# Seven fields of a DLRM tower fetched row by row on SyncE, and table splits by way of PSUM, on one Trainium2 core

## The chip, the cores and the metric

The kernel runs on one core of a Trainium2 chip. The metric is the device time of one execution in microseconds. A profile is one further execution, recorded by the hardware profiler; its times are those of the rows below. PE is TensorE, DVE is VectorE, ACT is ScalarE, POOL is GpSimd and SP is SyncE.

## What is computed

For 2048 samples with 32 categorical fields each, the embedding row (256 floats) of each field's id is taken from the field's table (1000, 1250 or 12500 rows). All 496 dot products of two different fields of a sample, with 16 dense values, form a row of 512 features, which goes through a three-layer tower:

```
e = jnp.stack([tbl_0[ids[:, 0]], ..., tbl_31[ids[:, 31]]], axis=1)   # 2048 x 32 x 256
dots = jnp.einsum('bnd,bmd->bnm', e, e)
z = dots[:, iu, ju]                       # the 496 pairs i < j
h = jnp.concatenate([z, dense_ctx], axis=1)
h = jnp.maximum(h @ W_top1 + b_top1, 0.0) # 512 -> 512
h = jnp.maximum(h @ W_top2 + b_top2, 0.0) # 512 -> 256
y = h @ W_top3                            # 256 -> 1
```

## The kernel before

The samples are worked in 16 tiles of 128. In each tile the fields reach TensorE in one of two ways.

*Gathered fields* (27 of 32, 28 in the last tile): GpSimd issues one indirect DMA per field, which brings 128 rows of 1 KB into a slot of `rows` (L347). Fields are grouped into eight units of three or four, `c0` to `c7`; the buffer holds seven units (`ROWS`). In all there are 15 x 27 + 28 = 433 gathers. TensorE turns a unit (L365, two 128x128 transposes per field).

*Looked-up fields* (five tables of 1000 rows, four in the last tile): the table stays in SBUF as three bf16 parts whose sum is the float32 value, 125 partitions x 8 rows each. A look-up `l0` to `l4` is 48 matmuls of a part with a one-hot matrix (L378), summed in PSUM. VectorE makes the one-hots (L508, eight operations for a field and tile) from ids that SyncE loads for each tile (`hot_ids`, L293).

Both end in a slot of a ring of two PSUM buffers (`ring_ps`, `RING` = 2). VectorE copies the first 128 dimensions and ScalarE the other 128 of each use to `turned` (L499), and TensorE can write a slot again only when both have moved its previous content. Then `d0` to `d7` form the dot products (L398), VectorE transposes them (`squares`, L529) and picks pairs with ScalarE (L282), `f` transposes the features (L410), `1.0` to `1.3` and `2.0`, `2.1` are the layers (L419, L431). The tower of a tile runs two periods late, the dots one.

The order on TensorE, VectorE and ScalarE is one list per period, written by hand (`schedule`). A middle period and the last one:

```
order = ("c0 d0 f l0 c1 d1 1.0 1.1 d2 c2 l1 d3 c3 1.2 1.3 d4 c4 l2 d5 c5 2.0 2.1 d6 "
         "c6 l3 d7 c7 l4")
order = ("c0 d0 f l0 d1 1.0 d2 l1 1.1 d3 c1 l2 1.2 d4 l3 1.3 d5 d6 2.0 c2 d7 2.1 c3 f+ d0+ 1.0+ 1.1+ "
         "d1+ c4 1.2+ 1.3+ d2+ c5 d3+ 2.0+ 2.1+ d4+ c6 d5+ c7")
```

Tile 0 has its own: `c0 c1 c2 c3 c4 l0 c5 l1 c6 l2 c7 l3 l4`. The five tables are split during it, table 0 first of all and tables 1 to 4 right after the moves of c0, c2, c4 and c5 (`SPLIT_AFTER`), on ScalarE and VectorE in their program order. The split of a table works on halves of 1024 columns: ScalarE casts the half to bf16 (L593), VectorE subtracts the part from the loaded values (L515), ScalarE casts the rest (L596), VectorE subtracts again and writes the third part (L518). All its operands are in SBUF. The loaded tables lie in the buffer that tile 1's `turned` uses, so tile 1's first move waits for all splits.

SyncE's queue holds the loads of ids, tables and weights, then, tile by tile, a wait for the one-hots and the load of the hot ids of the tile after next, and the store of the result.

Of the kernel before, what the change touches and what calls it, by code (L numbers as in the profile page):

```python
# [12 lines left out]
P = 128  # L13
# [16 lines left out]

def hots(t, n_tiles):


    return HOT - 1 if t == n_tiles - 1 else HOT


def schedule(t, n_tiles):
# [18 lines left out]
    late = {"c": 0, "l": 0, "d": 1, "f": 2, "1": 2, "2": 2}  # L56
# [3 lines left out]
def units(t, n_tiles, n_fields):  # L60
# [41 lines left out]

def in_quarters(x):
# [6 lines left out]
def lay_out_ids(ids, fields):  # L110


    of_tile = ids[:, fields].reshape(-1, P, len(fields))
    gathered = of_tile.copy()
    h = hots(len(of_tile) - 1, len(of_tile))
    gathered[-1, :, h:] = in_quarters(of_tile[-1, :, h:])
    gathered = gathered.transpose(1, 0, 2).reshape(-1, P)
    looked_up = of_tile[:, :, :HOT].transpose(0, 2, 1).reshape(-1, P)
    return np.ascontiguousarray(np.concatenate([gathered, looked_up]), dtype=np.int32)


def first_rows(_, table_rows, fields):
# [5 lines left out]
    last[:, HOT - 1:] = in_quarters(begin[:, HOT - 1:])  # L128
# [3 lines left out]
def dlrm_tower(nc, dense, ids, starts, table, table_rows, fields, w1, b1, w2, b2, w3, out):  # L132
# [15 lines left out]
    VH = VC // 2  # L148
    DG = SQ // 8
    assert N == SQ and DC == 2 and ND == HALF and H1 == HIDDEN and VP * VC == V and VC % 2 == 0  # L150
# [3 lines left out]
    uses = [(t, kind, k) for period in range(TILES) for kind, k, t in schedule(period, TILES) if kind in "cl"]  # L154
    use_no = {use: n for n, use in enumerate(uses)}
    units_of = [units(t, TILES, N) for t in range(TILES)]
    cold = [(t, k) for t in range(TILES) for k in range(UNITS)]
    cold_no = {unit: n for n, unit in enumerate(cold)}
    assert all(max(map(len, of_tile)) <= FG and of_tile[-1][-1] == N - 1 for of_tile in units_of)
    assert sorted(uses) == sorted([(t, "c", k) for t, k in cold]  # L160
                                  + [(t, "l", k) for t in range(TILES) for k in range(hots(t, TILES))])
# [8 lines left out]
    def uses_until(t, quarter):  # L170
# [3 lines left out]
        return 1 + max(use_no[use] for use in uses if use[0] == t and (use[1] == "l" or use[2] < many))  # L174
# [6 lines left out]
    with ExitStack() as ctx:  # L181
# [11 lines left out]
        rows = [sb(f"rows{r}", [P, FG, D]) for r in range(ROWS)]  # L193
        turned = [sb(f"turned{u}", [P, DC, P, N]) for u in range(2)]
# [23 lines left out]
        ring_ps = [psum(f"ring_ps{k}", [P, DC, FG, P]) for k in range(RING)]  # L218
        dots_ps = psum("dots_ps", [P, SQ, N])
# [18 lines left out]
        parts_made_act = sem("parts_made_act")  # L238
        parts_made_dve = sem("parts_made_dve")
        hot_ids_landed = [sem(f"hot_ids_landed{u}") for u in range(2)]  # L240
        one_hot_made = sem("one_hot_made")
        rows_landed = [sem(f"rows_landed{r}") for r in range(ROWS)]
        ring_ready = sem("ring_ready")
# [22 lines left out]
        def halves(x):  # L266


            return [x[:, u * VH:(u + 1) * VH, :] for u in range(2)]

        def part(k, j):


            return halves(parts[:, k, j, :, :])
# [13 lines left out]
        ids_hot = ids[n_rows:, :].rearrange("(t h) s -> t (h s)", h=HOT)  # L288

        @block.sync  # L290
        def _(sp):
            def load_hot_ids(t):
                sp.dma_start(hot_ids[t % 2][:].rearrange("p h s -> p (h s)"),  # L293
                             ids_hot[t:t + 1, :].to_broadcast([P, HOT * P])).then_inc(hot_ids_landed[t % 2], 16)

            def load_table(j):
                if j >= LOADED:

                    sp.wait_ge(parts_made_dve, 4 * (j + 1 - LOADED))
# [5 lines left out]

# [364 lines left out]
```

## Time and profile before

| | |
|---|---|
| Median of three runs | 590.15 us (588.84 to 591.08) |
| Profiled execution | 590.6 us, of which the span from the first to the last instruction is 588.5 us |
| TensorE busy | 534.4 us (91%) |
| GpSimd busy | 423.2 us (72%) |
| VectorE busy | 293.4 us (50%) |
| ScalarE busy | 161.2 us (27%) |
| DMA queue of the gathers | 34.2% of 16 engines |

Busy time is the time in which an instruction of the engine ran; register work, waits and the issue of DMAs by SyncE aren't counted. The rows further down give start and length in microseconds from the start of the span, the engine, the line, the operation, and in brackets the idle time before it with what ended it.

### The profile page before, as it was taken

The page shows a single profiled execution, that of the slowest core. Times are in us where ns is not written, and L with a number is a line of the kernel's source. Part 1 is how long each engine was busy: PE and PEld are TensorE (multiplying, and loading weights), DVE is VectorE, ACT ScalarE, POOL GpSimd, SP SyncE. Part 2 cuts the span into 40 slices and gives each one's busy share as a digit, 9 for nine tenths or more (in the row PEclk, how much of TensorE's full clock was granted, in tenths as well). Part 3 has the DMA queues.
Part 4 walks back from the last instruction along what each step waited for, and adds up shares of the span by engine and source line. Part 5 has one row for each costly group of instructions (what it writes and reads, how often), then busy time and mean ns, then how long its engine had stood idle before and what let it go on. Part 6 is the DMA issues. An engine that isn't in the chain of part 4 may idle for free.

```text
span 588.5 us, 29291 instructions
## 1 busy us (share of the span) xinstructions
PE 534.4 (91%) x13555; PEld 495.3 (84%) x13555; DVE 293.4 (50%) x945; ACT 161.2 (27%) x324; POOL 423.2 (72%) x440
## 2 busy tenths in 40 slices
PE   0356999999999999999999999998999999999996
PEld 0346888999999998999899898988989998899885
DVE  3768564463636545463745446364454635451222
ACT  3364123232222222222222222221222222221221
POOL 6878777777777777777777777777777777777700
PEclk9998999999999999999999999999999999999998
DMA  8994434343343434343343434344343433333300
GB/s 208 271 280 134 132 105 128 109 125 112 106 130 109 132 105 130 111 128 106 110 126 109 130 104 132 106 112 127 107 128 111 130 106 109 108 105 110 109 5 3
DMA packets 29742, 71.29 MB, mean 121 GB/s; under 512 B 10049, under 2 KB 10449, under 8 KB 29621
## 3 DMA queue, kind: packets, MB, share of 16 engines
q0 software_dynamic: 20784, 56.78, 34.2%
q1 hardware_dynamic: 8837, 12.64, 7.5%
q8 instruction: 107, 1.75, 1.2%
q14 instruction: 14, 0.11, 0.1%
HBM read 69.38 MB, written 0.01 MB: 118 GB/s over the span
## 4 chain that ended last, share of the span: by engine, by line
PE 66%; POOL 15%; DMA 9%; issue 6%; DVE 4%; ACT 1%; SPq 0%; POOLq 0%
PE ring_ps L378 24%; POOL rows L347 15%; PE dots_ps L398 14%; PE ring_ps L365 14%; DMA rows<-in_table,ids_all 8%; PE feat_ps L419 8%; PE hid_ps L431 3%; DVE one_hot L508 1%; DVE turned L515 1%; PE feat_ps L410 1%; DVE squares L529 1%; DVE parts L518 1%; PE ring_ps L449 0%; PE dots_ps L449 0%; DVE turned L499 0%
## 5 line engine op out<-in xcount | busy, mean ns | idle before, releaser
L347 POOL DMA_INDIRECT rows<-in_table,ids_all x433 | 422.4, 975 | 133.8 <-issue 120.4
L378 PE MATMUL ring_ps<-one_hot,parts 125*128 125x128 bf16 x3792 | 227.7, 221 | 6.7 <-DVE turned L499 6.7
L378 PEld LDWEIGHTS ring_ps<-one_hot,parts 125*128 125x128 bf16 x3792 | 221.0, 99 | 8.5 <-issue 7.6
L499 DVE COPY turned<-ring_ps 128x128 f32<-128x128 f32 (+2 forms) x207 | 108.7, 531 | 188.6 <-PE ring_ps L365 105.2
L499 ACT COPY turned<-ring_ps 128x128 f32<-128x128 f32 (+2 forms) x207 | 107.6, 522 | 336.3 <-PE ring_ps L365 184.2
L365 PE MATMUL ring_ps<-ident,rows 128*128 128x128 f32 x866 | 125.0, 286 | 39.1 <-DMA rows<-in_table,ids_all 38.5
L508 DVE TENSOR_SCALAR one_hot<-hot_ids,row_no 125x128 bf16<-125x128 int32 (+1 forms) x600 | 128.1, 299 | 61.5 <-PE ring_ps L378 61.5
L365 PEld LDWEIGHTS ring_ps<-ident,rows 128*128 128x128 f32 x866 | 95.7, 144 | 47.9 <-DMA rows<-in_table,ids_all 27.9
L398 PEld LDWEIGHTS dots_ps<-turned 128*32 128x32 f32 x8192 | 91.4, 110 | 25.9 <-issue 11.7
L398 PE MATMUL dots_ps<-turned 128*32 128x32 f32 x8192 | 110.5, 200 | 2.5 <-ACT turned L499 1.2
L419 PE MATMUL feat_ps<-feats,w_sb 128*128 128x128 f32 x480 | 60.5, 279 | 0.0
L419 PEld LDWEIGHTS feat_ps<-feats,w_sb 128*128 128x128 f32 x480 | 56.1, 192 | 0.7
L431 PE MATMUL hid_ps<-w_sb,hid 128*128 128x256 f32 x120 | 28.9, 382 | 0.0
L431 PEld LDWEIGHTS hid_ps<-w_sb,hid 128*128 128x128 f32 x120 | 21.5, 190 | 2.4
L611 ACT ACTIVATE hid<-feat_ps,b_sb 128x128 f32<-128x128 f32 x60 | 17.2, 368 | 18.7 <-PE feat_ps L419 18.7
L529 DVE STREAM_TRANSPOSE squares<-dots_ps 128x512 f32<-128x512 f32 x32 | 20.9, 692 | 2.6 <-PE dots_ps L398 2.6
L545 DVE TENSOR_TENSOR hid_ps<-hid_ps,b_sb 128x256 f32<-128x256 f32 x16 | 6.9, 432 | 24.3 <-PE hid_ps L431 17.3
L282 ACT COPY picked<-squares 128x240 f32<-128x240 f32 x16 | 6.5, 405 | 40.2 <-DVE squares L529 40.2
L515 DVE TENSOR_TENSOR turned<-turned,parts 125x1024 f32<-125x1024 f32 x10 | 11.8, 1224 | 11.3 <-ACT parts L593 11.3
L518 DVE TENSOR_TENSOR parts<-turned,parts 125x1024 bf16<-125x1024 f32 x10 | 12.0, 1240 | 0.0
L593 ACT CAST parts<-turned 125x1024 bf16<-125x1024 f32 x10 | 9.9, 1043 | 7.2 <-DMA turned<-in_table 7.2
L606 ACT COPY feats<-feat_ps 128x512 f32<-128x512 f32 x15 | 8.8, 586 | 10.4 <-PE feat_ps L410 10.4
(34 smaller groups left out, 64.6 us busy)
## 6 DMA issues: line engine op xcount, KB each, us to landing
rows<-in_table,ids_all POOLq DMA_INDIRECT x433
hot_ids<-in_ids SPq DMA_DIRECT2D x16, 320.0 KB, 4.0
turned<-in_table SPq DMA_DIRECT2D x5, 896.0 KB
w_sb<-in_W_top SPq DMA_DIRECT2D x1, 1024.0 KB
turned<-in_table SPq DMA_DIRECT2D x5, 104.0 KB
w_sb<-in_W_top SPq DMA_DIRECT2D x1, 512.0 KB
ids_all<-in_ids SPq DMA_DIRECT2D x1, 240.0 KB, 13.3
dense_sb<-in_dense_ctx SPq DMA_DIRECT2D x1, 128.0 KB, 19.6
```

Of the source, the lines that this page charges most:

```text
L347: pool.indirect_dma_start(rows[n % ROWS][:, a, :], None, table, bass.IndirectOffsetOnAxis(ap=ids_all[:, t, f:f + 1], axis=0),).then_inc(ro ...
L365: last = pe.transpose(ring_ps[use % RING][:, c, a, :], rows[n % ROWS][:, a, c * P:(c + 1) * P], ident[:])
L378: last = pe.matmul(ring_ps[use % RING][:, c, 0, :], parts[:, x, h, v, c * P:(c + 1) * P], one_hot[:, v, h, :], start=(v == 0 and x == 0), ...
L398: last = pe.matmul(dots_ps[q * SQ:(q + 1) * SQ, g, :], x, x, start=(c == 0), stop=(c == DC - 1))
L419: last = pe.matmul(hid1_ps[:, m, :], w1_sb[:, c, m * P:(m + 1) * P], feats[:, c, :], start=(c == 0), stop=(c == FC - 1))
L431: last = pe.matmul(hid2_ps[:], hid1[:, c, :], w2_sb[:, c, :], start=(c == 0), stop=(c == C1 - 1))
L499: copy(turned[t % 2][:, c, samples, slots[0]:slots[-1] + 1], ring_ps[use % RING][:, c, 0:len(slots) // fields_in, :].rearrange("p a (f s) ...
L508: last = dve.tensor_scalar(one_hot[:, v, h:end, :], hot_ids[t % 2][0:VP, h:end, :], row_no[:, v:v + 1], None, ALU.is_equal)
L515: dve.tensor_tensor(x, x, part(0, j)[u], ALU.subtract).then_inc(parts_made_dve, 1)
L518: dve.tensor_tensor(part(2, j)[u], x, part(1, j)[u], ALU.subtract).then_inc(parts_made_dve, 1)
L529: dve.transpose(squares[:, rows_j.start * N:rows_j.stop * N].rearrange("p (j i) -> p j i", i=N), dots_ps[:, :, rows_j].rearrange("p s j -> ...
L611: act.activation(hid1[:, m, :], hid1_ps[:, m, :], ACT.Relu, bias=b1_sb[:, m:m + 1]).then_inc(hid1_moved, 1)
```

## The change

Two things change. First, a third way for a field to come in: SyncE loads ids into registers, 16 at a time, and issues one DMA of 1 KB per sample, 128 for a field. One field of tiles 3, 5 and 7 comes so instead of by a gather, and in the last tile four fields (0 to 3) do, which were looked up before; the last tile has no look-ups and no one-hots now. TensorE turns them as a unit `s`, ahead of `l4` in tiles 3, 5 and 7 and behind `f` in the last. There are four buffers for single fields (`SINGLES`). The hot ids of later tiles are loaded from ScalarE's queue, since SyncE is busy. Second, the split of a table works on four pieces of two rows (512 columns) instead of halves of four rows, and ScalarE writes the first part also to PSUM, VectorE writes the rest to PSUM, and both of VectorE's subtractions read one operand from PSUM.

```
+LAST_SINGLES = 4
+SINGLE_OF = (3, 5, 7)
+AT_A_TIME = 16
+SINGLES = 4
 def hots(t, n_tiles):
-    return HOT - 1 if t == n_tiles - 1 else HOT
+    return 0 if t == n_tiles - 1 else HOT
+def singles(t, n_tiles, n_fields):
+    if t == n_tiles - 1:
+        return range(LAST_SINGLES)
+    return range(n_fields - (t in SINGLE_OF), n_fields)
...
+        if t in SINGLE_OF:
+            order = order.replace("l4", "s l4")
     elif t == n_tiles - 1:
-        order = ("c0 d0 f l0 d1 1.0 d2 l1 1.1 d3 c1 l2 1.2 d4 l3 1.3 d5 d6 2.0 c2 d7 2.1 c3 f+ d0+ 1.0+ 1.1+ "
+        order = ("c0 d0 f s d1 1.0 d2 1.1 c1 d3 1.2 d4 1.3 d5 d6 2.0 c2 d7 2.1 c3 f+ d0+ 1.0+ 1.1+ "
                  "d1+ c4 1.2+ 1.3+ d2+ c5 d3+ 2.0+ 2.1+ d4+ c6 d5+ c7")
...
+            def fetch_single(n):
+                field = fields[single[n][1]]
+                first, count = sum(table_rows[:field]), table_rows[field]
+                of_field = table[first:first + count, :]
+                if n >= SINGLES:
+                    sp.wait_ge(ring_ready, DC * (use_no[single[n - SINGLES][0], "s", 0] + 1))
+                for p in range(0, P, AT_A_TIME):
+                    _, row_of = nc.values_load_multi_w_load_instructions(
+                        single_ids[n:n + 1, p:p + AT_A_TIME], engines=[mybir.EngineType.SP], min_val=0, max_val=count - 1,
+                        skip_runtime_bounds_check_because="an id is a row of its table")
+                    for a in range(AT_A_TIME):
+                        sp.dma_start(single_rows[n % SINGLES][p + a:p + a + 1, :], of_field[bass.ds(row_of[a], 1), :]
+                                     ).then_inc(single_landed[n % SINGLES], 16)
...
-            for t in range(TILES):
-                if t + 2 < TILES:
-                    sp.wait_ge(one_hot_made, max(made_by(t, h) for h in range(hots(t, TILES))))
-                    load_hot_ids(t + 2)
+            sp.wait_ge(single_ids_landed, 16)
+            for n in range(len(single)):
+                fetch_single(n)
...
+            def turn_singles(t):
+                use = use_no[t, "s", 0]
+                numbers = [n for n, (of_tile, f) in enumerate(single) if of_tile == t]
+                for n in numbers:
+                    pe.wait_ge(single_landed[n % SINGLES], 16 * P * (n // SINGLES + 1))
+                for c in range(DC):
+                    ring_free(use, c)
+                    for a, n in enumerate(numbers):
+                        last = pe.transpose(ring_ps[use % RING][:, c, a, :], single_rows[n % SINGLES][:, c * P:(c + 1) * P], ident[:])
+                    last.then_inc(ring_ready, 1)
...
             def split(j):
-                halves_of = halves(loaded[j % LOADED])
-                for u, x in enumerate(halves_of):
-                    dve.wait_ge(parts_made_act, 4 * j + 1 + u)
-                    dve.tensor_tensor(x, x, part(0, j)[u], ALU.subtract).then_inc(parts_made_dve, 1)
-                for u, x in enumerate(halves_of):
-                    dve.wait_ge(parts_made_act, 4 * j + 3 + u)
-                    dve.tensor_tensor(part(2, j)[u], x, part(1, j)[u], ALU.subtract).then_inc(parts_made_dve, 1)
+                def third(i):
+                    dve.wait_ge(second_made, i + 1)
+                    dve.tensor_tensor(piece(parts[:, 2, j], i), rest_ps[i % 2][0:VP], piece(parts[:, 1, j], i), ALU.subtract).then_inc(third_made, 1)
+                for i in of_table(j):
+                    dve.wait_ge(first_spread, i + 1)
+                    if i > 1:
+                        dve.wait_ge(second_made, i - 1)
+                        dve.wait_ge(third_made, i - 1)
+                    dve.tensor_tensor(rest_ps[i % 2][0:VP], piece(loaded[j % LOADED], i), first_ps[i % 2][0:VP], ALU.subtract).then_inc(rest_made, 1)
+                    if i > of_table(j)[0]:
+                        third(i - 1)
+                third(of_table(j)[-1])
...
             def split(j):
-                halves_of = halves(loaded[j % LOADED])
-                for u, x in enumerate(halves_of):
-                    act.copy(part(0, j)[u], x).then_inc(parts_made_act, 1)
-                for u, x in enumerate(halves_of):
-                    act.wait_ge(parts_made_dve, 4 * j + 1 + u)
-                    act.copy(part(1, j)[u], x).then_inc(parts_made_act, 1)
+                def rest(i):
+                    act.wait_ge(rest_made, i + 1)
+                    act.copy(piece(parts[:, 1, j], i), rest_ps[i % 2][0:VP]).then_inc(second_made, 1)
+                for i in of_table(j):
+                    act.copy(piece(parts[:, 0, j], i), piece(loaded[j % LOADED], i)).then_inc(first_made, 1)
+                    if i > 1:
+                        act.wait_ge(rest_made, i - 1)
+                    act.wait_ge(first_made, i + 1)
+                    act.copy(first_ps[i % 2][0:VP], piece(parts[:, 0, j], i)).then_inc(first_spread, 1)
+                    if i > of_table(j)[0]:
+                        rest(i - 1)
+                rest(of_table(j)[-1])
...
+                    if kind == "c" and k == UNITS // 2 and t + 2 < TILES and hots(t + 2, TILES):
+                        act.wait_ge(one_hot_made, max(made_by(t, h) for h in range(hots(t, TILES))))
+                        load_hot_ids(act, t + 2)
```

## Rows read from the trace of the kernel before

**Rows 1.** The page, part 1: busy time and share of the span.

```profile
PE 534.4 (91%) x13555; PEld 495.3 (84%) x13555; DVE 293.4 (50%) x945; ACT 161.2 (27%) x324; POOL 423.2 (72%) x440
```

**Rows 2.** The page, part 4: the chain that ended last, by engine.

```profile
PE 66%; POOL 15%; DMA 9%; issue 6%; DVE 4%; ACT 1%; SPq 0%; POOLq 0%
```

**Rows 3.** The gathers' line: shortest, median, longest ns; idle us and times.

```profile
L347 POOL DMA_INDIRECT rows<-in_table,ids_all x433: 945/949/2831, 3.7 to 556.8; - x145
...
  issue: 120.4, 395
  PE ring_ps L365: 8.5, 28
```

**Rows 4.** Timeline of GpSimd, the first 50 us: start, length.

```profile
12.64 0.95 POOL L347 DMA_INDIRECT rows<-in_table,ids_all  x1 [0.30 <-issue]
13.90 1.96 POOL L347 DMA_INDIRECT rows<-in_table,ids_all  x1 [0.30 <-issue]
...
26.34 2.47 POOL L347 DMA_INDIRECT rows<-in_table,ids_all  x1 [0.30 <-issue]
...
47.79 2.83 POOL L347 DMA_INDIRECT rows<-in_table,ids_all  x1 [0.30 <-issue]
```

**Rows 5.** Timeline of all engines, the table splits and look-up l2.

```profile
9.20 1.99 ACT L593 CAST parts<-turned 125x1024 bf16<-125x1024 f32 x2 [7.18 <-DMA turned<-in_table]
...
12.62 2.42 DVE L518 TENSOR_TENSOR parts<-turned,parts 125x1024 bf16<-125x1024 f32 x2
...
42.88 2.40 DVE L518 TENSOR_TENSOR parts<-turned,parts 125x1024 bf16<-125x1024 f32 x2
...
49.77 2.41 DVE L518 TENSOR_TENSOR parts<-turned,parts 125x1024 bf16<-125x1024 f32 x2
...
52.61 4.36 PE L378 MATMUL ring_ps<-one_hot,parts 125*128 125x128 bf16 x48 [3.39 <-DVE turned L499]
```

**Rows 6.** Timeline of TensorE: the turn c0 of tiles 3, 6, 15.

```profile
125.66 1.04 PE L365 MATMUL ring_ps<-ident,rows 128*128 128x128 f32 x8
...
223.96 1.04 PE L365 MATMUL ring_ps<-ident,rows 128*128 128x128 f32 x8
...
530.16 1.09 PE L365 MATMUL ring_ps<-ident,rows 128*128 128x128 f32 x8
```

**Rows 7.** Timeline of TensorE, last tile: look-up, its successor, turn c7.

```profile
543.43 2.85 PE L378 MATMUL ring_ps<-one_hot,parts 125*128 125x128 bf16 x48
546.11 1.11 PE L419 MATMUL feat_ps<-feats,w_sb 128*128 128x128 f32 x8
...
572.15 0.87 PE L365 MATMUL ring_ps<-ident,rows 128*128 128x128 f32 x6
```

**Rows 8.** The chain in order of time: a landing in a middle tile.

```profile
288.19 4.03 DMA rows<-in_table,ids_all
```

**Rows 9.** Groups by line and form: busy us, mean ns of one.

```profile
L518 DVE TENSOR_TENSOR parts<-turned,parts 125x1024 bf16<-125x1024 f32 x10 | 12.0, 1240 | 0.0
...
L593 ACT CAST parts<-turned 125x1024 bf16<-125x1024 f32 x10 | 9.9, 1043 | 7.2 <-DMA turned<-in_table 7.2
...
L606 ACT COPY feats<-feat_ps 128x512 f32<-128x512 f32 x15 | 8.8, 586 | 10.4 <-PE feat_ps L410 10.4
L545 DVE TENSOR_TENSOR hid_ps<-hid_ps,b_sb 128x256 f32<-128x256 f32 x16 | 6.9, 432 | 24.3 <-PE hid_ps L431 17.3 <-PE hid_ps L456 7.0
```

**Rows 10.** Timeline, look-up l4 of tiles 1 and 3, VectorE's moves.

```profile
89.05 2.84 PE L378 MATMUL ring_ps<-one_hot,parts 125*128 125x128 bf16 x48 [1.53 <-DVE turned L499]
...
155.86 2.85 PE L378 MATMUL ring_ps<-one_hot,parts 125*128 125x128 bf16 x48
...
157.61 0.84 DVE L499 COPY turned<-ring_ps 128x384 f32<-128x384 f32 x2
```

**Rows 11.** Timeline: SyncE's issues of small DMAs.

```profile
38.04 0.57 SPq L321 DMA_DIRECT2D w_sb<-in_W_top  x1
...
160.45 0.33 SPq L293 DMA_DIRECT2D hot_ids<-in_ids  x1
```

More of the change, by code:

```diff
@@ L55, in schedule @@
         order = "d6 d7"
-    late = {"c": 0, "l": 0, "d": 1, "f": 2, "1": 2, "2": 2}
+    late = {"c": 0, "l": 0, "s": 0, "d": 1, "f": 2, "1": 2, "2": 2}
     return [(x[0], int(x[1:].strip(".+") or 0), t - late[x[0]] + x.count("+")) for x in order.split()]
 def units(t, n_tiles, n_fields):
-    h = hots(t, n_tiles)
-    n = n_fields - h
-    many = UNITS // QUARTERS if t == n_tiles - 1 else UNITS
+    last = t == n_tiles - 1
+    begin = LAST_SINGLES if last else hots(t, n_tiles)
+    n = n_fields - hots(t, n_tiles) - len(singles(t, n_tiles, n_fields))
+    many = UNITS // QUARTERS if last else UNITS
     n //= UNITS // many
     sizes = [n // many + (k < n % many) for k in range(many)] * (UNITS // many)
-    return [range(h + sum(sizes[:k]), h + sum(sizes[:k + 1])) for k in range(UNITS)]
+    return [range(begin + sum(sizes[:k]), begin + sum(sizes[:k + 1])) for k in range(UNITS)]
 def slot_order(table_rows):
@@ L100, in pick_order, with all_singles @@
     return rows[:, :, None], columns[None, None, :]
+def all_singles(n_tiles, n_fields):
+    return [(t, f) for t in range(n_tiles) for f in singles(t, n_tiles, n_fields)]
 def in_quarters(x):
@@ L147, in dlrm_tower @@
     VP = V // VC
-    VH = VC // 2
+    VS = 2
+    PIECES = VC // VS
     DG = SQ // 8
-    assert N == SQ and DC == 2 and ND == HALF and H1 == HIDDEN and VP * VC == V and VC % 2 == 0
+    assert N == SQ and DC == 2 and ND == HALF and H1 == HIDDEN and VP * VC == V and VC % VS == 0
     assert all(table_rows[f] == V for f in fields[:HOT])
-    uses = [(t, kind, k) for period in range(TILES) for kind, k, t in schedule(period, TILES) if kind in "cl"]
+    uses = [(t, kind, k) for period in range(TILES) for kind, k, t in schedule(period, TILES) if kind in "cls"]
     use_no = {use: n for n, use in enumerate(uses)}
@@ L157, in dlrm_tower @@
     cold = [(t, k) for t in range(TILES) for k in range(UNITS)]
+    single = all_singles(TILES, N)
     cold_no = {unit: n for n, unit in enumerate(cold)}
-    assert all(max(map(len, of_tile)) <= FG and of_tile[-1][-1] == N - 1 for of_tile in units_of)
+    assert all(max(map(len, of_tile)) <= FG for of_tile in units_of)
     assert sorted(uses) == sorted([(t, "c", k) for t, k in cold]
-                                  + [(t, "l", k) for t in range(TILES) for k in range(hots(t, TILES))])
+                                  + [(t, "l", k) for t in range(TILES) for k in range(hots(t, TILES))]
+                          + sorted({(t, "s", 0) for t, f in single}))
     one_hots = [(0, h) for h in range(hots(0, TILES))]
@@ L173, in uses_until @@
         many = UNITS if t < TILES - 1 else UNITS // QUARTERS * (quarter + 1)
[L174 removed]
+        return 1 + max(use_no[use] for use in uses if use[0] == t and (use[1] in "ls" or use[2] < many))
     def landed_count(n):
@@ L193, in dlrm_tower @@
         rows = [sb(f"rows{r}", [P, FG, D]) for r in range(ROWS)]
+        single_rows = [sb(f"single_rows{u}", [P, D]) for u in range(SINGLES)]
+        single_ids = sb("single_ids", [len(single), P], I32)
         turned = [sb(f"turned{u}", [P, DC, P, N]) for u in range(2)]
@@ L218, in dlrm_tower @@
         ring_ps = [psum(f"ring_ps{k}", [P, DC, FG, P]) for k in range(RING)]
+        with ExitStack() as early:
+            first_ps = [early.enter_context(nc.psum_tensor(f"first_ps{u}", [P, VS, D], F32)) for u in range(2)]
+            rest_ps = [early.enter_context(nc.psum_tensor(f"rest_ps{u}", [P, VS, D], F32)) for u in range(2)]
         dots_ps = psum("dots_ps", [P, SQ, N])
@@ L242, in dlrm_tower @@
         rows_landed = [sem(f"rows_landed{r}") for r in range(ROWS)]
+        single_ids_landed = sem("single_ids_landed")
+        single_landed = [sem(f"single_landed{u}") for u in range(SINGLES)]
         ring_ready = sem("ring_ready")
@@ L264, in made_by, with piece, of_table @@
             return one_hots.index((t, h)) + 1
[L266 to L274, printed above, removed]
+        def piece(x, i):
+            return x[:, i % PIECES * VS:(i % PIECES + 1) * VS, :]
+        def of_table(j):
+            return range(j * PIECES, (j + 1) * PIECES)
         def pick(copy, half):
@@ L496, in move_turned @@
                 skipped = units_of[t][k][0] - units_of[t][k - k % (UNITS // QUARTERS)][0]
-                first = hots(t, TILES) + QUARTERS * skipped
+                first = LAST_SINGLES + QUARTERS * skipped
                 slots = range(first, first + QUARTERS * len(units_of[t][k]))
```

43 lines of the change are left out of this document (26 added, 17 removed).

## Prediction

> **What bounds the kernel now.** I read the page first. TensorE is busy for 91% of the span and nothing else is near it [rows 1], yet the chain that ended last holds TensorE for 66% only, with GpSimd's gathers and their landings for another quarter [rows 2]. So two engines share the job, and the question is where each rules. The view of the gathers' line settles GpSimd's half: 433 of them with a median of 949 ns, and between them gaps of 120.4 / 395 = 0.305 us that wait for nothing; the 28 gaps that a ring slot is said to have ended are no longer (8.5 / 28 = 0.304) [rows 3]. GpSimd never stops from 3.7 us to 557.8 us. One gather and its gap take 1.254 us, so 433 need 543.0 of these 554.1 us, and the remaining 11.1 us are gathers that took longer. Most of these lie in the first 50 us: five of 1.96, 1.96, 1.99, 1.96 and 2.83 us start between 13.9 and 47.8 us, all while VectorE subtracts in the table split, against 0.95 us undisturbed; three more there lost 0.52 us together [rows 4]. The split cost GpSimd 5.95 + 0.52 = 6.5 us, the wide one-hot (26.34 us) another 1.5.
>
> TensorE is late at first. Its look-ups need split tables and a free ring slot, and VectorE can't empty a slot while it stands in a split: look-up l2 of tile 0 starts at 52.61 us after 3.39 us of waiting for VectorE [rows 5]. Then TensorE is hardly ever idle and catches up. The first turn (c0) of tile 3 starts at 125.66 and that of tile 6 at 223.96 us, so a period of TensorE alone is (223.96 - 125.66) / 3 = 32.77 us [rows 6]. GpSimd's period is 27 gathers, 27 x 1.254 = 33.9 us. From tile 6 on TensorE waits for rows: at 32.77 us a period c0 of tile 15 would start at 223.96 + 9 x 32.77 = 518.9, and it starts at 530.16 [rows 6]. TensorE has 11.3 us of slack there, and GpSimd none. In the last tile the sides change once more: the last gather is issued at 556.8 [rows 3], and c7, which turns its rows, runs only at 572.15 [rows 7]. Elsewhere a unit's rows land some 4 us after its last gather starts [rows 8], so from 530 us to the end TensorE's own work decides.
>
> **The sum is made against the profiled execution**, 588.5 us of span and 590.6 us in all; the three timed runs have a median of 590.15, so 0.5 us come off at the end. A difference under 0.5% (3 us) is about what this kernel's measurement can't tell from no change.
>
> **Gathers.** Tiles 3, 5 and 7 have 26 gathers instead of 27, the last tile 28 as before: 3 x 1.254 = 3.8 us less for GpSimd. Its 6.5 us of stretched gathers may go too, as the new subtractions have one operand in PSUM: between 0 and 6.5, and I take 6.5, since the stretching follows the two-SBUF-operand subtractions. GpSimd alone would then let c0 of tile 15 start at 530.2 - 10.3 = 519.9, and without any relief at 526.4.
> The row at 12.64 us shows a gather of 0.95 us that starts just as a subtraction does, next to the one at 13.90 that took 1.96 [rows 4]. The Trainium skill (SBUF — State Buffer, "Who interferes with whom") says that a VectorE instruction with two SBUF inputs keeps out a GpSimd instruction that reads SBUF, and one with a single SBUF input outside the two-port modes doesn't; by that rule the whole 6.5 us goes, by the undisturbed row a part of it might not have come from the lock. The choice moves only the first rival below, 568.4 against 574.9 us.
>
> **The split.** Per table ScalarE did four casts of 1.04 us and VectorE four subtractions of 1.23 us; the first table took 9.20 to 15.04 [rows 5, 9]. Now there are four pieces of 512 columns with three copies on ScalarE and two subtractions on VectorE each. ScalarE's nearest rows are 0.59 us for 512 columns out of PSUM and 1.05 for 1024; VectorE's are 0.43 us for 256 columns and 1.24 for 1024, so 0.70 for 512 [rows 9]. With 0.6 to 0.65 us a copy, ScalarE's twelve take 7.8 us, and the last piece's subtraction, copy and subtraction follow each other: the round ends some 8.55 us after it starts, not 5.84. I bound it with 7.3 (copies of 0.52, half of 1.04) and 10 us (0.1 us of handing over at each step). Splits of tables 0 to 2 hide behind the landing of rows. The split of table 3 starts at 39.5 as before, since it follows the late rows of c4, and ends at 48.15 instead of 45.28 [rows 5]. VectorE then does l0's move, its one-hots and c5's move, 2.65 us, and only at 50.8 starts on table 4, of which ScalarE has two pieces ready: 6.55 us more, 57.35 instead of 52.18. What is late next is l2, which waits for exactly this: +5.1 us (3 to 8 by the bounds). As TensorE is saturated from there on, the 5.1 us pass on whole.
>
> **The extra unit s in tiles 3, 5 and 7.** It stands between c7 and l4. The ring has two slots, so l4 now waits until VectorE has emptied c7's. In tile 3 l4 starts at 155.86, right behind c7, while VectorE is at the squares and comes to c7's move at 157.61, done at 158.2 [rows 10]. So l4 starts 2.3 us later; the one field fewer in the turns gives 0.3 back: 2.0 us per s. Tile 1 shows the pattern already: l4 at 89.05 waited 1.53 us for such a move [rows 10]. 3 x 2.0 = 6.0 us, between 4.6 (by the 1.53) and 8.
>
> **Where TensorE is at tile 15.** 125.66 + 5.1 + 12 x 32.77 + 6.0 = 530.0. This lies behind both of GpSimd's bounds, so TensorE paces the whole run and tile 15 begins where it did (530.16): -0.2 us. What GpSimd gains is eaten by the two delays.
>
> **The last tile.** Four look-ups of 2.85 us go; what follows one begins 2.68 us after its start, so 4 x 2.7 = 10.8 [rows 7]. One unit s of eight transposes comes, 1.0 us net (c0 of the same size takes 1.09 before its successor's overlap [rows 6]). Net -9.8 us. Rows no longer hidden by look-ups: the last gather starts at 556.8 less the 3.8 us of fewer gathers, at the latest, and lands 4.0 us later, at 557; TensorE reaches c7 at 572.15 - 10.0 = 562. Covered by 5 us or more; without that cover GpSimd would decide. The one-hots for tile 15 (32 small VectorE operations) and look-up waits hide behind other work, as did what they did before.
>
> **The rest.** The hot ids' DMAs move from SP's queue to ScalarE's, after c4: 13 issues of 0.33 to 0.57 us [rows 11], in a place where ScalarE's next move waits for a 2.85 us look-up; zero, and 13 x 0.4 = 5 us spread out if that cover were gone. SP now issues 896 DMAs of one row. It is free at 38.04 + 0.57 + one gap, some 39 us; queued behind them is only the store of the result. Their issue was never seen from a register. The cheapest issue in the trace is 0.33 us and comparable small ones go to 0.57 [rows 11]; the 56 loads of 16 ids and the register work add to that. I take 0.33 + 0.05 between issues + 0.1 = 0.48 us a row: 39 + 896 x 0.48 = 469 us. Tile 3's field is due at 161 (0.95 us a row would do), tile 5's at 229 (0.74), tile 7's at 297 (0.67), the last four at about 532 (0.55). In time, by 60 us at most: zero. The upper bound, 0.57 + 0.15, is late.
>
> **Sum.** 588.5 - 0.2 - 9.8 = 578.5 us of span, 580.6 in all, 580.2 against the median.
>
> **Rival one, faster: GpSimd keeps the pace.** If the splits take no longer than before and s finds c7 moved, TensorE has its 11.3 us of slack against GpSimd's 10.3 and tile 15 starts at 519.9: 568.4 us of span, 570 in all; without relief of the gathers 526.4, 574.9 and 577. For it: two-row pieces could overlap better than the sum of copies says. Against it: rows 5 show VectorE's absence from the ring as the very thing that made l2 late. Chance 0.22.
>
> **Rival two, slower: SP is too slow for the last tile.** It decides from (532 - 39) / 896 = 0.55 us a row; at 0.56 the gain is gone. At 0.60 the last row lands at 577 instead of being wanted at 532, and the kernel takes 580 + 45 = 625 us; at 0.72, with tiles 5 and 7 late too, 730. For it: an issue of 0.57 us stands in the trace [rows 11], and register work that the trace doesn't show is added. Against it: 0.33 us for a DMA to 128 partitions [rows 11]. Chance 0.20.
> The trace has no load of a register, so its price is in no term above beyond the guess of 0.1. The Trainium skill (DMA: Bandwidth & Descriptors, "Latency and other measured facts") puts the floor of a register load from memory at about 600 ns. As an estimate, 56 loads add 34 us, 0.04 a row, and 896 separate ones would make a row 0.93 us; no run here shows it yet.
>
> **Rival three: both delays are real but larger**, a round of 10 us and 2.7 us per s, so that TensorE reaches tile 15 at 535 or later: 585 to 590. Chance 0.08. The forecast with its own range of 575 to 586 has 0.50. The range of 569 to 597 takes in the forecast, both forms of rival one, rival three and the start of rival two, where SP is late by up to 17 us. Faster by over 0.5%: 0.74, within 0.5%: 0.06, slower: 0.20.
>
> **What the changed profile would show.** The last VectorE subtraction of the split ending near 57 us and l2 right behind it; no gather over 1.2 us in the first 50 us but at the wide one-hot; TensorE waiting in l4 of tiles 3, 5 and 7 for VectorE, some 2 us each; c0 of tile 15 near 530; nothing on TensorE waiting for the single rows; SP's last issue near 470. The forecast fails if c0 of tile 15 starts near 520 (rival one), or if SP's issues, start to start, exceed 0.55 us (rival two).

## The result, and the profile after

The changed kernel takes 581.59 us (median of 4 runs, the profiled one among them, 581.24 to 582.26) against 590.41 us before (also 4 runs): a ratio of 0.9856 with a 95% interval of 0.9834 to 0.9878. The forecast was 580.2 us. The profiled execution has a span of 579.3 us. Its page, parts 1 and 4 (lines have moved: gathers are L400, turns L418, look-ups L442, moves L567, one-hots L576, dots L462, single rows L429):

```profile
PE 523.8 (90%) x13371; PEld 487.5 (84%) x13371; DVE 290.0 (50%) x933; ACT 173.4 (30%) x364; POOL 410.5 (71%) x437
...
PE 85%; DVE 5%; ACT 5%; DMA 2%; issue 2%; POOL 1%; ACTq 0%; SPq 0%
```

The busy shares have hardly moved, but the chain has: GpSimd and its DMAs held 24% of it and hold 3% now. Against [rows 2], TensorE sets the pace of nearly the whole run. TensorE's turns say the same: these are their waits for rows (us in total, times), first before the change, then after it.

```profile
  PE ring_ps L365: 38.5, 17
...
  PE ring_ps L418: 25.7, 5
```

The five that are left all lie in tile 0, the last at 33.13 us. The last gather for c0 of tile 15 starts at 517.20, 13.9 us ahead of that turn; before the change it was 3.4 us (526.77), about the time that a landing takes. The gathers' line, with shortest, median and longest ns, and idle us and times:

```profile
L400 POOL DMA_INDIRECT rows<-in_table,ids_all x430: 940/946/1104, 3.9 to 547.2; - x144
...
  issue: 116.7, 383
  PE ring_ps L418: 13.0, 30
```

No gather is over 1.104 us, where [rows 3] had one of 2.831. Summed over the timeline's rows, gathers of the first 55 us lost 0.4 us against their median instead of 8.4. But GpSimd now waits in three places for TensorE to free a slot of `rows`. They exceed the normal gap of 0.305 us by 3.8 us together, and behind the third GpSimd never waits again:

```profile
69.51 0.94 POOL L400 DMA_INDIRECT rows<-in_table,ids_all  x1 [1.45 <-PE ring_ps L418]
75.21 0.94 POOL L400 DMA_INDIRECT rows<-in_table,ids_all  x1 [2.25 <-PE ring_ps L418]
...
80.97 0.94 POOL L400 DMA_INDIRECT rows<-in_table,ids_all  x1 [1.06 <-PE ring_ps L418]
```

The split, in the timeline of all engines, beside [rows 5]; after it the forms of three of its five instructions:

```profile
9.81 0.62 ACT L671 CAST parts<-turned 125x512 bf16<-125x512 f32 x1 [7.77 <-DMA turned<-in_table]
...
11.08 0.70 DVE L590 TENSOR_TENSOR rest_ps<-turned,first_ps 125x512 f32<-125x512 f32 x1 [7.40 <-ACT first_ps L676]
...
16.27 1.43 DVE L582 TENSOR_TENSOR parts<-rest_ps,parts 125x512 bf16<-125x512 f32 x2
...
54.55 1.43 DVE L582 TENSOR_TENSOR parts<-rest_ps,parts 125x512 bf16<-125x512 f32 x2
...
56.41 4.47 PE L442 MATMUL ring_ps<-one_hot,parts 125*128 125x128 bf16 x48 [4.78 <-DVE turned L567]
```

```profile
L590 DVE TENSOR_TENSOR rest_ps<-turned,first_ps 125x512 f32<-125x512 f32 x20 | 13.8, 695 | 16.3 <-ACT first_ps L676 16.3
L582 DVE TENSOR_TENSOR parts<-rest_ps,parts 125x512 bf16<-125x512 f32 x20 | 13.7, 686 | 0.4
...
L676 ACT CAST first_ps<-parts 125x512 f32<-125x512 bf16 x20 | 11.8, 589 | 1.9 <-ACT parts L671 0.4
```

The first round takes 9.81 to 17.70 us, 7.9 instead of 5.84. Of VectorE's 16.3 us of idle time ahead of L590, 7.4 are the wait for the first table to land and be cast; the other 8.9, over the five rounds, are waits for ScalarE's copies to PSUM. The last round ends at 55.98, and l2 starts right behind it. TensorE's turns c0 of tiles 3 and 15, beside [rows 6]:

```profile
130.42 1.04 PE L418 MATMUL ring_ps<-ident,rows 128*128 128x128 f32 x8
...
531.05 1.04 PE L418 MATMUL ring_ps<-ident,rows 128*128 128x128 f32 x8
```

The stop at s in tile 3, with the granted clock of the stretches around it (columns: us, then PE, PEld, DVE, ACT, POOL busy, PEclk, DMA share, GB/s):

```profile
160.03 0.38 PE L429 MATMUL ring_ps<-ident,single_rows 128*128 128x128 f32 x2
...
161.70 0.87 DVE L567 COPY turned<-ring_ps 128x384 f32<-128x384 f32 x2
...
162.40 1.87 PE L442 MATMUL ring_ps<-one_hot,parts 125*128 125x128 bf16 x16 [1.98 <-DVE turned L567]
...
166.65 1.05 PE L418 MATMUL ring_ps<-ident,rows 128*128 128x128 f32 x8
```

```profile
160.00:163.00 3.00, 1.02 (x11) 0.81 (x10) 2.57 (x8) 1.09 (x3) 2.21 (x3) 0.89 0.29 90
163.00:166.00 3.00, 3.00 (x33) 3.00 (x32) 0.38 (x1) 0.00 (x0) 2.39 (x3) 0.54 0.46 126
```

l4 stands for 1.98 us until VectorE, behind the squares, moves c7. Then it runs with a granted clock of 0.54, so mostly at 1.2 and not 2.4 GHz: a matmul takes 1.87 / 16 = 0.117 us, double of its usual 0.06. From l4's start to the next turn 4.25 us pass; before the change it was 2.68. The stops at s in tiles 5 and 7 are as long (1.96 and 2.10 us), but the clock doesn't fall behind them.

SyncE's side of the single rows, number, then shortest, median and longest ns:

```profile
L353 SPq TENSOR_LOAD <-single_ids x56: 1185/1233/1398, 41.8 to 488.7; - x56
```

```profile
L357 SPq FUSED_REGOPS  x896: 46/46/55, 43.1 to 496.6; - x180
L357 SPq MOVE single_rows<-in_table x896: 29/29/38, 43.2 to 496.7; - x180
L357 SPq DMA_DIRECT2D single_rows<-in_table x896: 224/225/315, 43.2 to 496.8; - x180
```

A row takes SyncE (496.8 - 43.2) / 895 = 0.507 us from start to start: 0.225 for the issue, less than any issue of [rows 11], 0.075 of register work, 0.077 as its share of a load of 16 ids, and the rest between instructions. The last row is issued 36 us before the unit s of the last tile starts (533.29), and TensorE waits for none. Last, TensorE's timeline in the last tile, with two pauses in the dot products and the turn c7:

```profile
542.33 0.27 PE L462 MATMUL dots_ps<-turned 128*32 128x32 f32 x9 [0.97 <-issue]
...
546.35 0.34 PE L462 MATMUL dots_ps<-turned 128*32 128x32 f32 x17 [1.26 <-issue]
...
564.52 0.87 PE L418 MATMUL ring_ps<-ident,rows 128*128 128x128 f32 x6
```

From c0 to c7 it took 41.99 us and takes 33.47.

### The profile page after: what moved, and what is told of

It reads as the page before. It is cut to its first block, busy times and chain, and to the rows that moved or that the text cites. A ratio compares the mean times of both kernels' runs of the same rounds, so it can differ in the third digit from the quotient of the medians.

```text
span 579.3 us, 31727 instructions
## 1 busy us (share of the span) xinstructions
PE 523.8 (90%) x13371; PEld 487.5 (84%) x13371; DVE 290.0 (50%) x933; ACT 173.4 (30%) x364; POOL 410.5 (71%) x437
## 4 chain that ended last, share of the span: by engine, by line
PE 85%; DVE 5%; ACT 5%; DMA 2%; issue 2%; POOL 1%; ACTq 0%; SPq 0%
PE ring_ps L442 35%; PE ring_ps L418 17%; PE dots_ps L462 17%; PE feat_ps L483 10%; PE hid_ps L495 4%; DVE one_hot L576 2%; PE feat_ps L474 2%; ACT first_ps L676 1%; DMA rows<-in_table,ids_all 1%; DVE squares L604 1%; ACT parts L671 1%; ACT parts L667 1%; DVE turned L567 1%; DVE rest_ps L590 1%; ACT turned L567 1%
## 5 line engine op out<-in xcount | busy, mean ns | idle before, releaser
L400 POOL DMA_INDIRECT rows<-in_table,ids_all x430 | 409.7, 953 | 136.9 <-issue 116.7
L442 PE MATMUL ring_ps<-one_hot,parts 125*128 125x128 bf16 x3600 | 219.8, 222 | 19.0 <-DVE turned L567 19.0
L442 PEld LDWEIGHTS ring_ps<-one_hot,parts 125*128 125x128 bf16 x3600 | 213.3, 100 | 21.5 <-issue 20.7
L567 ACT COPY turned<-ring_ps 128x384 f32<-128x384 f32 (+2 forms) x207 | 106.5, 520 | 311.8 <-PE ring_ps L418 161.7
L567 DVE COPY turned<-ring_ps 128x384 f32<-128x384 f32 (+2 forms) x207 | 108.2, 530 | 178.0 <-PE ring_ps L418 101.5
L576 DVE TENSOR_SCALAR one_hot<-hot_ids,row_no 125x128 bf16<-125x128 int32 (+1 forms) x568 | 122.3, 303 | 60.4 <-PE ring_ps L442 59.4
L418 PE MATMUL ring_ps<-ident,rows 128*128 128x128 f32 x860 | 124.0, 285 | 25.9 <-DMA rows<-in_table,ids_all 25.7
L418 PEld LDWEIGHTS ring_ps<-ident,rows 128*128 128x128 f32 x860 | 95.2, 144 | 31.9 <-issue 16.2
L462 PEld LDWEIGHTS dots_ps<-turned 128*32 128x32 f32 x8192 | 92.2, 110 | 27.7 <-issue 15.3
L462 PE MATMUL dots_ps<-turned 128*32 128x32 f32 x8192 | 109.8, 200 | 5.1 <-issue 2.2
L590 DVE TENSOR_TENSOR rest_ps<-turned,first_ps 125x512 f32<-125x512 f32 x20 | 13.8, 695 | 16.3 <-ACT first_ps L676 16.3
L671 ACT CAST parts<-turned 125x512 bf16<-125x512 f32 x20 | 12.4, 618 | 7.8 <-DMA turned<-in_table 7.8
L582 DVE TENSOR_TENSOR parts<-rest_ps,parts 125x512 bf16<-125x512 f32 x20 | 13.7, 686 | 0.4
L667 ACT CAST parts<-rest_ps 125x512 bf16<-125x512 f32 x20 | 11.6, 581 | 3.2 <-DVE rest_ps L590 3.2
```

What stands on the lines that cost most here:

```text
L400: pool.indirect_dma_start(rows[n % ROWS][:, a, :], None, table, bass.IndirectOffsetOnAxis(ap=ids_all[:, t, f:f + 1], axis=0),).then_inc(ro ...
L418: last = pe.transpose(ring_ps[use % RING][:, c, a, :], rows[n % ROWS][:, a, c * P:(c + 1) * P], ident[:])
L442: last = pe.matmul(ring_ps[use % RING][:, c, 0, :], parts[:, x, h, v, c * P:(c + 1) * P], one_hot[:, v, h, :], start=(v == 0 and x == 0), ...
L462: last = pe.matmul(dots_ps[q * SQ:(q + 1) * SQ, g, :], x, x, start=(c == 0), stop=(c == DC - 1))
L567: copy(turned[t % 2][:, c, samples, slots[0]:slots[-1] + 1], ring_ps[use % RING][:, c, 0:len(slots) // fields_in, :].rearrange("p a (f s) ...
L576: last = dve.tensor_scalar(one_hot[:, v, h:end, :], hot_ids[t % 2][0:VP, h:end, :], row_no[:, v:v + 1], None, ALU.is_equal)
```

## Experiments

All twelve runs, with the kernel before and the changed one. "c0 of 3" and "of 15" are the starts of these turns in TensorE's timeline; "lost" is what the gathers of the first 55 us took beyond 0.949 us each, summed. Ratios are to the kernel before on the same chip. e7 and e9 have two runs each, e6 and e12 ten, the others four. Where the unit s stands ahead of c6, the table says "s early".

| run | span | median | ratio (95%) | c0 of 3 | c0 of 15 | lost |
|---|---|---|---|---|---|---|
| before | 588.5 | 590.41 | 1 | 125.66 | 530.16 | 8.4 |
| changed | 579.3 | 581.59 | 0.9856 (0.9834-0.9878) | 130.42 | 531.05 | 0.4 |
| e8 changed again | 584.4 | 582.78 | 0.9861 (0.982-0.9902) | 131.51 | 534.78 | 1.0 |
| e1 s early | 572.2 | 575.16 | 0.9779 (0.9746-0.9811) | 131.11 | 523.71 | 1.0 |
| e2 old split | 578.5 | 579.26 | 0.983 (0.9805-0.9855) | 126.47 | 527.98 | 10.0 |
| e3 last tile only | 574.3 | 575.98 | 0.9789 (0.9765-0.9814) | 130.89 | 526.63 | 0.9 |
| e4 split alone | 581.6 | 582.19 | 0.9885 (0.9864-0.9906) | 128.51 | 523.21 | 0.5 |
| e5 old split, s early | 577.6 | 578.75 | 0.9798 (0.9766-0.9829) | 127.27 | 528.10 | 9.6 |
| e6 look-ups kept | 590.7 | 592.03 | 1.0017 (0.9987-1.0047) | 131.36 | 533.26 | 1.0 |
| e7 loads of 8 | 582.8 | 584.2 | 0.9895 (0.9856-0.9935) | 130.42 | 533.43 | 1.6 |
| e9 loads of 4 | 610.0 | 613.75 | 1.0423 (1.0362-1.0484) | 130.56 | 530.43 | 0.4 |
| e10 short pieces, s early | 568.9 | 570.31 | 0.968 (0.9642-0.9718) | 122.63 | 518.85 | 2.0 |
| e11 as e1, last split later | 573.4 | 575.06 | 0.9767 (0.9728-0.9806) | 131.71 | 523.69 | 0.4 |
| e12 short pieces alone | 585.7 | 585.03 | 0.9921 (0.9889-0.9953) | 122.55 | 527.65 | 5.4 |

**e1, the unit s elsewhere.**

```diff
-            order = order.replace("l4", "s l4")
+            order = order.replace("c6 l3", "s c6 l3")
```

> The changed kernel with the unit s of tiles 3, 5 and 7 ahead of c6 instead of ahead of l4, nothing else. Theory (TensorE paces the whole run, and behind c7 the unit makes l4 wait for VectorE): the three stops, 8.2 us together in the changed kernel's profile (3.35, 2.39 and 2.5), go but for some tenths; c0 of tile 15 starts at about 523 us instead of 531.05 and the span is 571 to 572 us, 573.5 in all. Rival (GpSimd or the single rows pace, the stops are covered): span 579 as before the edit.

Measured: tile 15 at 523.71, 7.3 us earlier, span 572.2. The median of 575.16 is 1.7 us over the expected 573.5. In tile 3 TensorE passes from s by way of c6, l3, d7 and c7 to l4 without a stop, at the full clock:

```profile
155.61 0.44 PE L429 MATMUL ring_ps<-ident,single_rows 128*128 128x128 f32 x2
...
160.99 2.85 PE L442 MATMUL ring_ps<-one_hot,parts 125*128 125x128 bf16 x48
```

```profile
163.00:166.00 3.00, 3.00 (x93) 2.78 (x91) 2.52 (x11) 1.25 (x3) 2.13 (x3) 1.00 0.31 91
```

The stops were real and not hidden. The edit is a clear improvement on the change: the two intervals of the ratio don't overlap.

**e2, the old split under the rest of the change** (VectorE's and ScalarE's `split` with halves and their semaphores as before).

> The changed kernel with the table splits as they were before the change (halves of four rows, all operands in SBUF); single rows, order and last tile as changed. Theory (the new split only delays TensorE here, by 4.8 us at c0 of tile 3, and the freed gathers aren't needed): c0 of tile 3 at 125.7, c0 of tile 15 at 526.3, span 574.5 us, 577 in all, although the gathers in the first 50 us are stretched again by 6 to 7 us. Rival (the relief of the gathers is what brought the gain): span 580 to 586.

Measured: tile 3 at 126.47 and tile 15 at 527.98, 3 us earlier though the gathers lost 10.0 us again. The gathers' relief wasn't needed here, as the theory has it, but only just. The last gather for c0 of tile 15 and that turn:

```profile
524.13 0.95 POOL L395 DMA_INDIRECT rows<-in_table,ids_all  x1 [0.30 <-issue]
...
527.98 1.04 PE L413 MATMUL ring_ps<-ident,rows 128*128 128x128 f32 x8
```

They stand 3.85 us apart, which leaves no slack: with a faster TensorE GpSimd would pace, and e5 is that case. The span, 578.5, is 4 us over the forecast: 1.7 of it at tile 15; the rest behind it, where 50.5 us pass and not 48.25, with a granted clock of 0.84 from 570 us on against 0.94. The ratio's interval overlaps the changed kernel's, so the runs don't show an advantage.

**e3, single fields in the last tile only.**

```diff
-SINGLE_OF = (3, 5, 7)
+SINGLE_OF = ()
```

> The changed kernel without single fields in tiles 3, 5 and 7, so with 433 gathers and four single fields, all for the last tile. Theory: the three stops of TensorE go (8.2 us), and three gathers come back (3.8 us), so that c0 of tile 15 is bound by GpSimd at about 524.4 us against TensorE's own 522.8; span 572.5 to 573 us, 575 in all. Rival (the gathers taken off GpSimd are worth their 3.8 us): span 583.

Measured: 574.3, and tile 15 at 526.63 behind a wait for rows, 2.2 us later than expected. Taking three gathers off GpSimd was worth less than the stops that it brought; the three middle fields, where s stood, made the kernel slower.

**e4, the new split on the kernel before.**

> The kernel before the change with the new table split alone (pieces of two rows by way of PSUM); no single rows. Theory: without the stops at s TensorE reaches tile 15 at 523.7 us by its own pace, GpSimd's gathers are no longer stretched and let it start at 524.4; the last tile is as before, 58.35 us: span 582.8 us, 585 in all, so here the split gains 5.7 us. Rival (the longer split is a pure delay of TensorE): span 593, 595 in all.

Measured: 581.6 and tile 15 at 523.21, about as expected. The same edit that gains nothing in e2's comparison gains 1.1% (interval 0.9 to 1.4) where GpSimd sets the pace. Tile 3 starts only 2.85 us later than before the change (128.51), where the changed kernel is 4.76 us late.

**e5, both edits of e1 and e2.**

> The changed kernel with both edits at once: the table splits as before the change, and the unit s ahead of c6. Theory: TensorE alone would reach tile 15 at 126.5 + 392.6 + 0.5 = 519.6 us, but the gathers, stretched again by 6.5 us, let c0 of tile 15 start only at 526.4; GpSimd paces the end, span 574.7 us. So with s early the new split is worth 2.5 us (572.2 against 574.7), while with s behind c7 it was worth nothing. Rival (the split only ever delays TensorE): 572.2 - 4.7 = 567.5 us.

Measured: 577.6, 2.9 us over the theory, with tile 15 at 528.10; nothing like the rival's 567.5. The turn waited for this landing, in the chain in order of time:

```profile
523.39 4.67 DMA rows<-in_table,ids_all
```

So with s early and the old split GpSimd paces, and the new split's relief is worth something: tile 15 starts 4.4 us earlier in e1. The intervals of the ratios of e1 and e5 overlap, so this rests on the profiles.

**e6, the last tile as before** (`hots` gives 4 there, `singles` none, and the order is the old one; the middle tiles keep their single fields).

> The changed kernel with the last tile as before the change (four look-ups with their one-hots, no single fields there); three single fields in tiles 3, 5 and 7 and the new split stay. Theory: tile 15 begins at 531, as in the changed kernel, and the last tile takes its 58 us again instead of 48.25: span 588.5 to 589.5 us, no better than the kernel before. Rival (a part of the gain came ahead of the last tile): under 586.

Measured: 590.7, ratio 1.0017, so no gain is left. The whole gain lies in the last tile, and the rest of the change brings nothing by itself.

**e7, ids loaded 8 at a time.**

```diff
-AT_A_TIME = 16
+AT_A_TIME = 8
```

> The changed kernel with the ids loaded into registers 8 at a time instead of 16, so 112 loads instead of 56. In the changed kernel a row took SyncE 0.507 us, of which a load of 1.233 us for 16 rows is 0.077 and the rest 0.430; now 0.430 + 0.154 = 0.584 us. Theory (rival two of the prediction, from 0.55 us a row on): the last row is issued at 43.2 + 896 x 0.584 = 566.5 us, the unit s of the last tile, wanted at 533.3, waits 33 to 35 us for it, span 612 to 615 us; tiles 5 and 7 don't wait. Rival (SyncE's other work hides the loads, or rows can be late without harm): under 590.

Measured: 582.8 us, with no wait for the single rows. A miss, of my arithmetic and not of the bound: I had taken the load for a fixed price. It isn't. Number, shortest, median and longest ns in e7, and in e9 below:

```profile
L353 SPq TENSOR_LOAD <-single_ids x112: 727/784/945, 40.9 to 515.1; - x112
```

```profile
L353 SPq TENSOR_LOAD <-single_ids x224: 461/559/736, 39.5 to 561.2; - x112
```

Loads of 16, 8 and 4 take 1.23, 0.78 and 0.56 us, which is 0.336 us and 0.056 per id. A row took (519.0 - 41.8) / 895 = 0.533 us, and the last was issued 16.6 us before s started. That TensorE doesn't wait is what the bound of 0.55 says; the 3.5 us above the changed kernel's profile are within what e8 shows for the same code.

**e9, ids loaded 4 at a time.**

> The changed kernel with the ids loaded 4 at a time, 224 loads. A load took 1.232 us for 16 ids and 0.784 us for 8, so by a straight line 0.56 us for 4; a row then takes SyncE 0.430 + 0.140 = 0.570 us, past the bound of 0.55 that the prediction gave for the last tile. Theory: the last row is issued at 43 + 896 x 0.570 = 554 us, TensorE stands at the last tile's s, wanted at 533, for 21 to 23 us, span 600 to 604 us. Rival (late single rows do no harm, the bound was wrong): span under 586.

Measured: 610.0 us. A row takes (563.2 - 40.2) / 895 = 0.584 us, past the bound, and TensorE stands for 32 us. TensorE's timeline, and the granted clock while it stands:

```profile
564.72 1.94 PE L429 MATMUL ring_ps<-ident,single_rows 128*128 128x128 f32 x8 [31.97 <-DMA single_rows<-in_table]
```

```profile
537.00:550.00 13.00, 0.00 (x0) 0.00 (x0) 0.00 (x0) 0.00 (x0) 8.62 (x10) 0.51 0.36 105
```

The theory's direction and place hold. Its size was low because a row took 0.584 and not 0.570 us: the last one was issued at 563.2 instead of 554. What separates this kernel from the changed one is 0.077 us a row: rival two is real, and the change sits 8% below its bound of 0.55.

**e8, the changed kernel again.**

> The changed kernel once more, to stand beside the others on the same chip: span 579.3 us and 581.6 in all if the chip is the earlier one, and 0.9856 of the kernel before in any case. It sets the scale for differences of one to three microseconds between the variants.

The ratio is the same, the profile 5 us longer. Its look-up l4 of tile 7, and then that of the changed kernel's first profile:

```profile
300.40 4.42 PE L442 MATMUL ring_ps<-one_hot,parts 125*128 125x128 bf16 x48 [2.08 <-DVE turned L567]
```

```profile
299.63 2.84 PE L442 MATMUL ring_ps<-one_hot,parts 125*128 125x128 bf16 x48 [2.10 <-DVE turned L567]
```

The same stop costs 1.6 us more when the clock falls behind it. Where it falls differs between executions of one kernel, so single profiles of these variants can't be compared below some 5 us of span. The start of tile 15 varies less, but it varies: the changed kernel, e6, e7, e8 and e9 have the same order on TensorE up to there, and it lies between 530.43 and 534.78. e2's 527.98 is below all five, and e1's and e11's 523.7 are far below.

**e10, short pieces that stay in SBUF, s early.** On top of e5, the old instructions at half length (the semaphore counts follow and are left out here):

```diff
-    VH = VC // 2
+    VH = VC // 4
...
-            return [x[:, u * VH:(u + 1) * VH, :] for u in range(2)]
+            return [x[:, u * VH:(u + 1) * VH, :] for u in range(4)]
```

> The changed kernel with s ahead of c6, and with the table split in pieces of two rows that stay in SBUF: the old instructions at half their length, no copy to PSUM. It asks whether the gathers are freed by the PSUM operands or by the shorter pieces. Theory (two SBUF operands of VectorE hold the gathers up whatever the length): gathers of the first 55 us lose 7 to 10 us together as with the old split, c0 of tile 15 waits for rows until 526 to 528, span 574.5 to 577.5 us. Rival (a piece of 0.7 us is too short to hold a gather up): they lose under 3 us and tile 15 starts at 520 to 521, span 569 to 570 us, faster than 572.2 with PSUM.

The rival holds. The gathers' line, and one gather beside a row of subtractions:

```profile
L395 POOL DMA_INDIRECT rows<-in_table,ids_all x430: 942/946/1339, 3.8 to 544.9; - x144
```

```profile
29.47 2.52 DVE L578 TENSOR_TENSOR turned<-turned,parts 125x512 f32<-125x512 f32 x4
29.66 1.29 POOL L395 DMA_INDIRECT rows<-in_table,ids_all  x1 [0.30 <-issue]
```

Four gathers beside such subtractions lost 0.3 to 0.4 us each, the others next to nothing, where single ones had lost 1.0 to 1.9, and the first round took 9.34 to 15.03 us, no longer than the old one. Tile 3 starts at 122.63, even ahead of the kernel before, and tile 15 at 518.85 with GpSimd and TensorE level: behind tile 0 TensorE waits for rows only there, for 1.14 us. At 0.968 this is the fastest version, 1.8% under the changed kernel.

**e12, short pieces on the kernel before.**

> The kernel before the change with one edit: the table split in four pieces of two rows instead of two halves, all operands in SBUF as before. Theory (from the variants so far: short pieces free the gathers without PSUM and don't lengthen the split): gathers of the first 55 us lose 2 us instead of 8.4, so GpSimd, which paced the kernel before from tile 6 to 15, lets tile 15 start at 530.2 - 6.4 = 523.8 us, TensorE could be there at 519: span 582 us, 584 in all, as good as the new split by way of PSUM alone (581.6) and no better, since GpSimd paces both. Rival (the split's length matters here too): 578 to 579.

Measured: 585.7, worse than the theory's 582, and ten runs spread from 581.65 to 588.01. In the profile, whose run took 587.8 us, most of the gathers' loss is one gather:

```profile
43.06 2.47 DVE L515 TENSOR_TENSOR turned<-turned,parts 125x512 f32<-125x512 f32 x4
43.38 5.39 POOL L347 DMA_INDIRECT rows<-in_table,ids_all  x1 [0.30 <-issue]
...
45.46 2.48 DVE L518 TENSOR_TENSOR parts<-turned,parts 125x512 bf16<-125x512 f32 x4
```

Eight subtractions in SBUF back to back held one gather for 4.4 us. Short pieces don't free the gathers surely. e10 has eight such subtractions back to back at the same place, and the gather among them took 1.26 us; its four runs lie within 1.4 us, and why it was spared isn't settled. With one operand in PSUM no gather beside a subtraction took more than 1.07 us, in any of the nine profiles with the new split.

**e11, e1 with the split of table 4 behind c6.**

```diff
-SPLIT_AFTER = [("c", 0), ("c", 2), ("c", 4), ("c", 5)]
+SPLIT_AFTER = [("c", 0), ("c", 2), ("c", 4), ("c", 6)]
```

> The changed kernel with s ahead of c6 and the split of table 4 behind the moves of c6 instead of c5. Theory (the split keeps VectorE from emptying the ring, and l2 was the look-up that waited; now l2 doesn't wait and only l3 and l4 do): TensorE is some 1 us ahead at tile 3, span 571 to 572 us against 572.2. Rival (the delay only moves to l4 whole): 572 to 574.

Measured: 573.4, tile 15 at 523.69 as in e1 (523.71). l2 doesn't wait now, but l3 does, for 5.59 us. The delay moves whole, as the rival said, though to l3 and not to l4.

## Why the prediction was right, and where its terms were off

- **Who paces.** The forecast rested on TensorE taking the pace from GpSimd for the whole run, so that what the gathers save isn't seen. The chain (TensorE 85%), the 13.9 us between the last gather and c0 of tile 15, and e2 show it. c0 of tile 15 was forecast at 530.0 and started at 531.05. That it came so close is partly luck: the stops at s took 2.2 us more than forecast, the split's delay 0.3 less, and the twelve periods without the stops 0.9 less together than at 32.77 us each.
- **The split's delay**: +5.1 us forecast, all of it at l2. There it was 3.8 (l2 at 56.41 and not 57.7, against 52.61 before); up to tile 3 it grew to 4.76. The round was put at 8.55 us and the first took 7.9, as ScalarE's copies take 0.58 to 0.62 and follow each other without a gap. By e4 the split alone delays tile 3 by 2.85 us, by e2 it is 126.47 to 130.42 = 3.95 on top of the rest of the change, and that rest alone makes 0.8. So a part of the 4.76, about 1 us, belongs to neither alone. What it comes from isn't shown; the hot ids' DMAs on ScalarE's queue, put at zero, were not tried by themselves.
- **The unit s**: 6.0 us forecast, 8.2 measured, the worst term. Mechanism and place were right (e1 takes the stops away and gains 7.3 us). The wait itself was sized well, 1.96 to 2.10 us of 2.3. What was missing is above all the clock, which fell after the stop of tile 3 and made l4 1.6 us longer; the other 0.6 over the three tiles have no cause shown.
- **The last tile**: -9.8 us forecast, 58.35 to 48.25 = -10.1 measured, and e6 puts all of the gain here. But it is two errors that cancel. c0 to c7 gave 8.5, with 2.2 us of new pauses in the dots that no release explains. The other 1.6 came after c7, where nothing was changed: the granted clock of that stretch was 0.89 before and 0.98 after, and e2, with 0.90 there, has 16.65 us again instead of 14.8. So that part is luck of the clock in one profile.
- **The gathers' relief**: put at 6.5, it was 8.0, since the gathers beside the wide one-hot lost less too (1.10 us each; up to 2.01 in e7). In the sum it was put at nothing, and e2 confirms that tile 15 doesn't need it. It wasn't quite nothing at the start: the split of table 3, put at 39.5 us "as before", began at 37.85, as its rows came earlier. I named no wait of GpSimd for a slot of `rows`; there are 3.8 us of them, between 68 and 81 us.
- **Why the gathers are free.** Beside the new split no gather took over 1.104 us. This agrees with the rule of the Trainium skill (SBUF — State Buffer, "Who interferes with whom"), that a VectorE instruction with two SBUF inputs shuts out a GpSimd instruction that reads SBUF, and one with a single SBUF input, outside the two-port modes, doesn't. e10 shows that the cost of two SBUF inputs was smaller with shorter instructions, and e12 that short ones are no protection.
- **SyncE**: 0.48 us a row forecast, 0.507 measured, so the last issue was at 496.8 and not near 470; the bound of 0.55 lies between e7 (0.533, no wait) and e9 (0.584, 32 us). The issue was cheaper (0.225, not 0.33), and loads, register work and the time between instructions dearer (0.28, not 0.15). Loads of 4 ids took 0.56 us (shortest 0.461), the loads of 16 ids of this kernel 1.23. The Trainium skill (DMA: Bandwidth & Descriptors, "Latency and other measured facts") gives a floor of about 600 ns for a load; the loads of 4 ids lie a little below it, and the measurement decides.
- **Rivals**: the first one, GpSimd keeping the pace at 519.9, didn't come, but e10 reaches just that state: 518.85 and 568.9 us, where the rival said 519.9 and 568.4. The third, larger delays, is what e8's single profile looks like (tile 15 at 534.78) and not the median.

## What to carry to other kernels

When two engines share the pace, an edit's worth is read from who leads in the stretch behind it: the same split was worth 1.1% alone and nothing beside the other edits. Before inserting a unit into a hand-written order over a ring of two, look at what the emptying engine does just then; moving s ahead of c6 gained about half as much again as the whole change had (0.9779 against 0.9856). And before paying extra copies to take an operand elsewhere, try the cheap half of the edit (here the shorter pieces) by itself, in several runs.

## What the runs showed of the hardware

- A register load on SyncE took about 0.336 us and 0.056 per id (1.233, 0.784, 0.559 us for 16, 8, 4); a DMA of one 1 KB row with its address from a register was issued in 0.225 us, faster than the 0.33 us of a broadcast to 128 partitions.
- VectorE's subtractions of 1.24 us with both operands in SBUF stretched a gather from 0.95 to as much as 2.84 us (e2); those of 0.69 to 0.70 us left most gathers alone, stretched four to about 1.3 (e10) and one to 5.39 (e12); beside subtractions with one operand in PSUM none took over 1.07 us.
- After a stop of about 2 us TensorE's granted clock fell to 1.2 GHz at some places and not at others (l4 of tile 7: 4.42 and 2.84 us after equal stops), and while it stood for 32 us (e9) it was at 0.51, so at 1.2 GHz.
